# Order of SyncE's loads in a step, and the layout in which the first block's rows are turned and stored

## The diff under test

Three edits go together. In `step_loads` SyncE issues the current step's own pieces k = 3 and 4 (fields 24 to 38) before the next step's layer 0, not after. The first block's chunks are turned like all other blocks, by half-dimensions: eight transposes of 20 columns, to 20 partitions, in place of two to 80 partitions, with two copies by ScalarE in place of one, and they are stored in runs of 1 KB in place of 128 bytes. In a chunk's 512 columns the order changes with it, from dimension by sample to half by sample by eight dimensions, and so the copy `take_turned` writes with a stride, and the sum over dimensions runs over two axes. The fields stored a second time are 20, not 24; the third and fourth turn of the first block change their places.

```diff
--- before.py
+++ after.py
@@ -34,8 +34,8 @@
 TILES, SHORT_K = 20, 19
 RING_X = 32
 
-AGAIN = 24
-X0_ROWS = 1 + FIELDS + AGAIN
+AGAIN = 20
+X0_ROWS = 1 + FIELDS + 29
 
 GROUPS = {
     0: [((LAST_0, SHORT_0), OWN), ((0, 1), SHARED), ((2, 3), WHOLE), ((4,), WHOLE)],
@@ -60,7 +60,6 @@
 
 
 FIRST_GATHERS, FIRST_WIDTH = 10, 10 * DIM
-HALF_GATHERS = FIRST_GATHERS // 2
 
 
 def tiles_of(layer, wanted):
@@ -134,7 +133,7 @@
 FIRST = Section([(0, 0), (1, 0)] + steps_of([1]), plain=True)
 LOOP = Section(steps_of(range(2, 2 + STEPS)))
 
-FIRST_TURNS, FIRST_TURNS_AT = {0: 1, 3: 2, 6: 3}, {0: 1, 5: 2, 9: 3}
+FIRST_TURNS, FIRST_TURNS_AT = {0: 1, 3: 2, 8: 3}, {0: 1, 5: 2, 13: 3}
 LAST = Section(steps_of(range(2, STEPS)) + [(2, STEPS - 1)])
 assert len(LOOP.groups) % P_RING == 0 and LOOP.splits % HI_RING == 0
 
@@ -232,7 +231,8 @@
 
         h1 = sb("h1", [128, TOP1 // 128, TOP_ROWS])
         x0_sb = h1[0:2 * FIELDS].rearrange("p a b -> p (a b)")
-        first_x0_sb = h1[0:HALF_GATHERS * DIM].rearrange("p c (f g b) -> p c f g b", f=4, g=2)
+
+        first_x0_sb = [h1[32 * c:32 * c + 2 * FIRST_GATHERS].rearrange("p a b -> p (a b)") for c in range(PER_BLOCK)]
         h2 = sb("h2", [128, TOP2 // 128, TOP_ROWS])
         eye_sb = sb("eye_sb", [128, 128])
 
@@ -244,7 +244,7 @@
 
 
         own, own_last = x1, spare[:, 0, :]
-        turned, first_turned = spare, spare[0:HALF_GATHERS * DIM, 1, :]
+        turned, first_turned = spare, [spare[0:2 * FIRST_GATHERS, 1, :], x2[0:2 * FIRST_GATHERS, :]]
         top_a = spare[:].rearrange("p a (m n) -> p (a m) n", n=TOP_ROWS)
         top_b, top_c = top_a[:, 0:2, :], top_a[0:1, 2, :]
 
@@ -333,19 +333,18 @@
             def store_first_x0(c):
 
                 if c < PER_BLOCK - 1:
-                    sp.wait_ge(first_turned_taken, c + 1)
+                    sp.wait_ge(first_turned_taken, TURNS * (c + 1))
                     signal = first_stored[c]
                 else:
                     sp.wait_ge(turned_taken, TURNS)
                     signal = x0_stored
                 sp.sem_inc(waited, 1)
-                halves = first_x0_sb.rearrange("p c f g b -> p c (f g) b")
+                fours = first_x0_sb[c].rearrange("p (f n) -> p f n", f=4)
                 base = x0_dram[c:c + 1, 0:1, :]
-                for row, p, half, n in ((0, 0, 0, 8), (FIELDS + HALF_GATHERS, 0, 1, 4), (FIELDS + 1, DIM, 0, 1)):
-                    rows = HALF_GATHERS * DIM - p
+                for row, p, four, n in ((0, 0, 0, 4), (FIELDS + 1, 2, 0, 1), (FIELDS + FIRST_GATHERS, 0, 1, 2)):
                     to = bass.AP(base.tensor, base.offset + row * COLS,
-                                 [[SAMPLES, rows], [HALF_GATHERS * COLS, n], [1, SAMPLES]])
-                    sp.dma_start(to, halves[p:, c, half:half + n, :]).then_inc(signal, 16)
+                                 [[COLS // 2, 2 * FIRST_GATHERS - p], [FIRST_GATHERS * COLS, n], [1, COLS // 2]])
+                    sp.dma_start(to, fours[p:, four:four + n, :]).then_inc(signal, 16)
 
             def load_layer0(section, j, rel):
 
@@ -421,11 +420,10 @@
                     r = rel // PER_BLOCK % 2
                     load_ids(2 * j + 2 + r, r, gathered_in(r, j + 1))
                 final = section is LAST and rel == STEPS - 1
-                if not final:
-                    load_layer0(section, j, rel + 1)
                 for k, tiles in ((3, range(0, 4)), (4, range(4, 8))):
                     load_x0(section, j, rel, k, used(section, j, rel - 1, tiles))
                 if not final:
+                    load_layer0(section, j, rel + 1)
                     for k in range(3):
                         load_x0(section, j, rel + 1, k, used(section, j, rel - 1, range(8 + 4 * k, 12 + 4 * k)))
                 if section is LOOP and rel % PER_BLOCK == 2 or section is LAST and rel == 2:
@@ -559,8 +557,8 @@
                 at = rel % STEPS * SAMPLES
                 nc.vector.tensor_reduce(
                     sums[:, :, at:at + SAMPLES],
-                    direct[:, rel % 2, :, :].rearrange("p w (d b) -> p w b d", d=DIM),
-                    AX.X, ALU.add).then_inc(reduced, 1)
+                    direct[:, rel % 2, :, :].rearrange("p w (h b q) -> p w b h q", h=2, q=DIM // 2),
+                    AX.XY, ALU.add).then_inc(reduced, 1)
 
             def section_products(section, j):
                 before = Counts(section, j)
@@ -612,21 +610,21 @@
         @block.scalar
         def _(act):
             def take_first_turned(c):
-                source = first_turned[:, 0:8 * SAMPLES].rearrange("p (g f b) -> p f g b", g=2, f=4)
-                act.wait_ge(first_turned_ready if c < PER_BLOCK - 1 else turned_ready,
-                            c + 1 if c < PER_BLOCK - 1 else TURNS)
-                copy = nc.scalar.copy(first_x0_sb[:, c], source)
-                if c < PER_BLOCK - 1:
-                    copy.then_inc(first_turned_taken, 1)
-                else:
-                    copy.then_inc(turned_taken, TURNS)
+                for g in range(TURNS):
+                    if c < PER_BLOCK - 1:
+                        act.wait_ge(first_turned_ready, TURNS * c + g + 1)
+                    else:
+                        act.wait_ge(turned_ready, g + 1)
+                    to = first_x0_sb[c].rearrange("p (f b q) -> p q f b", f=4, b=SAMPLES)[:, 4 * g:4 * (g + 1)]
+                    nc.scalar.copy(to, first_turned[g].rearrange("p (q f b) -> p q f b", q=4, f=4)
+                                   ).then_inc(first_turned_taken if c < PER_BLOCK - 1 else turned_taken, 1)
 
             def take_turned(b):
                 act.wait_ge(x0_stored, stored(b - 1))
                 for g in range(TURNS):
                     act.wait_ge(turned_ready, TURNS * b + g + 1)
-                    to = x0_sb.rearrange("p (c q b) -> p q c b", c=PER_BLOCK, q=DIM // 2)[:, 4 * g:4 * (g + 1)]
-                    nc.scalar.copy(to, turned[0:2 * FIELDS, g, :].rearrange("p (q c b) -> p q c b", q=4, c=PER_BLOCK)
+                    to = x0_sb.rearrange("p (n q) -> p q n", q=DIM // 2)[:, 4 * g:4 * (g + 1), :]
+                    nc.scalar.copy(to, turned[0:2 * FIELDS, g, :].rearrange("p (q n) -> p q n", n=ROWS)
                                    ).then_inc(turned_taken, 1)
 
             def copy_own(c):
@@ -645,6 +643,9 @@
                 c = before.chunk + p.chunk
                 offset = 0 if section is FIRST else len(FIRST.phases)
                 act.wait_ge(step_done, before.steps + done + 1)
+                if section is FIRST and p.n == 1:
+
+                    act.wait_ge(turned_taken, TURNS)
                 z, b, layer = acc[:, (offset + p.n) % 2, :], bias_sb[:, p.layer:p.layer + 1], p.layer
                 if layer < 2:
                     x, kept, ready = ((x1, slice(0, KEPT), x1_ready), (x2, slice(KEPT, 128), x2_ready))[layer]
@@ -742,15 +743,13 @@
             def turn_first(c):
                 pe.wait_ge(first_gathered[c] if c < PER_BLOCK - 1 else gathered[0], FIRST_ROWS)
                 if c > 0:
-                    pe.wait_ge(first_turned_taken, c)
-                for g in range(2):
-                    at = c * FIRST_WIDTH + g * HALF_GATHERS * DIM
-                    last = nc.tensor.transpose(first_turned[:, g * ROWS:(g + 1) * ROWS],
-                                               emb[:, 0, at:at + HALF_GATHERS * DIM], eye_sb[:])
-                    if c == PER_BLOCK - 1:
-                        last.then_inc(turned_ready, 1)
-                if c < PER_BLOCK - 1:
-                    last.then_inc(first_turned_ready, 1)
+                    pe.wait_ge(first_turned_taken, TURNS * c)
+                by_dim = emb[:, 0, c * FIRST_WIDTH:(c + 1) * FIRST_WIDTH].rearrange("p (r q) -> p q r", q=DIM // 2)
+                for g in range(TURNS):
+                    for q in range(4):
+                        last = nc.tensor.transpose(first_turned[g][:, q * ROWS:(q + 1) * ROWS],
+                                                   by_dim[:, 4 * g + q, :], eye_sb[:])
+                    last.then_inc(first_turned_ready if c < PER_BLOCK - 1 else turned_ready, 1)
 
             def turn(r, n):
```

## The program it belongs to

```python
e = jnp.stack([tbl_0[ids[:, 0]], ..., tbl_38[ids[:, 38]]], axis=1)     # 2048 x 39 x 16
x0 = xk = e
for idx, (W, b) in enumerate([(w0, b0), (w1, b1), (w2, b2)]):
    z = relu(jnp.einsum('bhd,bkd,hks->bsd', x0, xk, W) + b[None, :, None])   # s = 128
    if idx != 2:
        xk = z[:, :64, :]
        direct.append(z[:, 64:, :])
    else:
        direct.append(z)
logit = jnp.sum(jnp.concatenate(direct, axis=1), axis=-1)              # 2048 x 256
h = jnp.concatenate([logit, dense_ctx], axis=1)
h = jnp.maximum(h @ W_top1 + b_top1, 0.0)
h = jnp.maximum(h @ W_top2 + b_top2, 0.0)
y = h @ W_top3
```

## The kernel as it stood

| what | value |
|---|---|
| time before, median of 3 runs (2539.12 to 2547.15) | 2544.85 us |
| the profiled execution's own time | 2548.28 us |
| its span | 2546.5 us |
| mean granted TensorE clock, share of full speed | 0.987 |
| TensorE matmuls busy | 2432.9 us (96%) |
| VectorE busy | 2124.7 us (83%) |
| GpSimd busy | 1932.9 us (76%) |
| ScalarE busy | 1192.2 us (47%) |
| mean busy share of the 16 DMA engines for SyncE's queue | 82.0% |
| first product matmul starts at | 37.88 us |
| the first chunk's two transposes, and its copy out of PSUM | 0.62 us, 0.37 us |
| VectorE's sum over the 16 dimensions of a chunk, mean of 64 | 1991 ns |

### One profiled run, no edit

How to read it: one execution, slowest core, us unless ns; L and a number is a source line. 1 busy time by engine, 2 the same in 40 slices (tenths; PEclk the granted TensorE clock), 3 DMA queues, 4 the chain that set the end, 5 groups by cost and what they waited for, 6 DMA issues and landing times.

```text
span 2546.5 us, 31591 instructions
## 1 busy us (share of the span) xinstructions
PE 2432.9 (96%) x7748; PEld 1445.1 (57%) x7748; DVE 2124.7 (83%) x1994; ACT 1192.2 (47%) x1422; POOL 1932.9 (76%) x1208
## 2 busy tenths in 40 slices
PE   3899999999999999999999999999999999999998
PEld 1356555555555555555555556655566555566564
DVE  3689887898978988799887898888897888878993
ACT  1155454454444455445454554454544554444552
POOL 7588886887868878688877888878886887865652
PEclk9899999999999999999999999999999999999998
DMA  7889997988979989788887888969988789879980
GB/s 203 207 213 212 207 213 165 219 209 202 224 168 214 222 205 213 179 209 207 219 209 182 211 210 205 223 161 223 220 207 192 194 214 208 208 175 223 213 188 0
DMA packets 295893, 507.69 MB, mean 199 GB/s; under 512 B 39371, under 2 KB 57195, under 8 KB 295419
## 3 DMA queue, kind: packets, MB, share of 16 engines
q1 hardware_dynamic: 275659, 500.06, 82.0%
q0 software_dynamic: 20000, 5.16, 1.8%
q10 hardware_dynamic: 16, 0.01, 0.0%
HBM read 496.83 MB, written 8.27 MB: 198 GB/s over the span
## 4 chain that ended last, share of the span: by engine, by line
PE 40%; POOL 24%; issue 16%; DMA 7%; SPq 7%; DVE 4%; ACT 1%; POOLq 0%; DVEq 0%; ACTq 0%
PE acc L813 21%; POOL prod_lo L467 15%; POOL emb L450 9%; PE acc L837 6%; PE acc L823 5%; PE acc L821 5%; DVE prod L599 3%; DMA ids_sb<-ids 3%; DMA x_dram<-h 2%; DMA x_rep<-x_dram 2%; SPq L386 2%; SPq L383 1%; SPq L373 1%; SPq L369 1%; ACT prod_hi L697 1%
## 5 line engine op out<-in xcount | busy, mean ns | idle before, releaser
L467 POOL TENSOR_TENSOR prod_lo<-prod,prod_hi 128x1024 fp32r<-128x1024 f32 x562 | 1331.6, 2384 | 416.0 <-ACT prod_hi L697 409.6
L599 DVE TENSOR_TENSOR prod<-x,x_rep 128x1024 f32<-128x1024 f32 x1152 | 1336.8, 1216 | 171.6 <-PE acc L837 82.1
L813 PE MATMUL acc<-prod,w_whole 128*128 128x512 f32 x2944 | 1404.1, 597 | 1.4 <-DVE prod L599 0.9
L697 ACT CAST prod_hi<-prod 128x1024 fp32r<-128x1024 f32 x562 | 589.1, 1048 | 559.6 <-DVE prod L599 423.5
L813 PEld LDWEIGHTS acc<-prod,w_whole 128*128 128x128 f32 x2944 | 558.9, 191 | 426.3 <-issue 349.4
L837 PE MATMUL acc<-prod_lo,w_hi 128*128 128x512 f32 x1316 | 637.8, 554 | 40.5 <-POOL prod_lo L467 40.2
L450 POOL DMA_INDIRECT emb<-table,ids_sb x585 | 556.8, 952 | 137.9 <-issue 117.3
L821 PE MATMUL acc<-prod_hi,w_hi 128*128 128x512 f32 x1316 | 591.1, 449 | 30.0 <-ACT prod_hi L697 29.2
L823 PE MATMUL acc<-prod_hi,w_lo 128*128 128x512 f32 x1316 | 521.7, 396 | 0.0
L837 PEld LDWEIGHTS acc<-prod_lo,w_hi 128*128 128x128 f32 x1316 | 244.9, 189 | 298.5 <-issue 211.6
L821 PEld LDWEIGHTS acc<-prod_hi,w_hi 128*128 128x128 f32 x1316 | 248.0, 188 | 147.9 <-issue 58.2
(11 more groups left out here) (46 smaller groups left out, 647.3 us busy)
## 6 DMA issues: line engine op xcount, KB each, us to landing
x_rep<-x_dram SPq DMA_DIRECT2D x576, 512.0 KB, 12.1
shifts<-x_dram SPq DMA_DIRECT2D x384, 256.0 KB, 3.7
x_rep<-x_dram SPq DMA_DIRECT2D x64, 384.0 KB, 10.3
own_last_sb<-x_dram SPq DMA_DIRECT2D x64, 256.0 KB
shifts<-x_dram SPq DMA_DIRECT2D x256, 64.0 KB
own_sb<-x_dram SPq DMA_DIRECT2D x64, 256.0 KB, 4.0
emb<-table,ids_sb POOLq DMA_INDIRECT x585
x_rep<-x_dram SPq DMA_DIRECT2D x64, 128.0 KB, 11.4
```

The costliest lines, as they stand in the source:

```text
L467: nc.gpsimd.tensor_tensor(prod_lo[:, p:p + 2, :], prod[:, p:p + 2, :], prod_hi[:, hi:hi + 2, :].bitcast(f32), ALU.subtract).then_inc(pool_ ...
L599: nc.vector.tensor_tensor(to, x.unsqueeze(1).to_broadcast([128, n, COLS]), operand, ALU.mult).then_inc(prod_ready, 1)
L697: nc.scalar.copy(prod_hi[:, hi:hi + 2, :], src).then_inc(hi_ready, 1)
L813: last = nc.tensor.matmul(z, w_whole[:, k, :], prod[:, ring + i, :], start=first and i == 0, stop=final and i == len(g.tiles) - 1)
```

## On the chip

Change in run time: +6.0%.

The changed kernel takes 2699.88 us (median of 4 runs, 2680.19 to 2714.23) against 2546.0 us before (median of 4 runs, three of them those of the page before): a ratio of 1.0604, 95% interval 1.0529 to 1.0678. It is 154 us slower. The profiled execution of the changed kernel took 2714.23 us, the longest of the four.

What follows compares the result with a forecast made beforehand. It took TensorE to bound the steady state and transfers the start: 2544.85 - 8 (low parts) - 7 (start) = 2530 us, 8 in 10 between 2510 and 2546; faster 0.63, within 0.3% 0.27, slower 0.10.

Steps and rivals of the forecast that it cites:

- later by about as much: SyncE's loads, steady state: the next layer 0 leaves later by about the 4 to 6 us that fields 24 to 38 gain.
- has most of layers 2 and 1 left to land: SyncE's loads, steady state: the later layer 0 still has most of layers 2 and 1 in which to land.
- TensorE's wait for low parts: Steady state: TensorE's largest wait, 36.6 us for GpSimd's low parts, of which 8 us were taken as gain.
- VectorE's waits for k = 3 and 4: Steady state: 89.4 us of x0 slot waits, 2.6 us on average; most should go, reaching TensorE only in part.
- The way to the other side: Layer 0 behind four more products, shifts late: 0.3 us in each of 64 steps, 2 us lost at start; about 2556 us.
- The start: First block, bounded by transfers: eight times fewer packets take 8 to 10 us off the chain; net gain 7 us.
- the longer turn: First block: eight transposes and two copies per chunk for two and one; about 2 us on chunk 0's path.
- The sum over dimensions: VectorE's sum over 16 dimensions was said to keep its size, so no gain was counted.

## Looking back

### Why the prediction was wrong

**The main cause of the measured outcome** is the order of SyncE's loads. With the order alone the kernel took 2692.34 us against 2543.22 us before; with the order put back in the changed kernel 2525.59 us. It costs 149 us there and 174 us here; the other edits gain 18 us without it and nothing with it. The loss reaches TensorE, which bounds the kernel: outside the start and the end its waits rose from 42.3 to 172.5 us, and it was busy 33 us longer in all, at a mean granted clock of 0.958 in place of 0.987. Together that is nearly the 166 us by which the span grew.

**The step that failed:** the prediction let the next step's layer 0 leave "later by about as much" as the pieces k = 3 and 4 leave earlier, 4 to 6 us, and said that it "has most of layers 2 and 1 left to land". In the step around 250 us, counted from the end of VectorE's last product of the old layer 0, k = 3 did leave 6 us earlier (2.5 in place of 8.6 us behind it). But layer 0's first shifts left 8.3 us later (8.5 in place of 0.2 us), and own_sb, the operand of layer 0 that ScalarE copies, 10.5 us later (14.5 in place of 4.1 us): first come layer 2's products that free the slots, and then the issue of the five loads of k = 3 and 4. And the prediction put no price on landing in a full queue. Before, own_sb landed 4.0 us after its issue, since the queue was nearly empty (a busy share of 0.35 from 244 to 247 us). Behind 2 MB of k = 3 and 4 it took 21 us to land. So it was there 36 us after VectorE had ended the old layer 0, where by the median landing it had been 8 us, and a step of the kernel before takes 38.4 us in the mean (64 copies of own_sb from 35.9 to 2457.9 us). The time that was left to land was used up. From 180 to 2620 us ScalarE stood 103.1 us for own_sb and VectorE 66.1 + 21.9 us for shifts, where layer 0 had been in time.

**The slack of the transfers** was not counted for the steady state. A step moves 500 MB / 64 = 7.8 MB. At the 223 GB/s of a full stretch of the kernel before (40 to 60 us) that is 35 us, and by the queue's busy share 0.82 x 2546.5 / 64 = 33 us: by this estimate 3 to 6 us of a step were free. In the changed kernel the packets of a step take 0.889 x 2712.4 / 64 = 37.7 us, because each takes 142 ns in place of 121. That goes with the order too (139 ns with the order alone, 123 ns with it put back), and it alone would take most of the free time. How much of the loss is the late start of layer 0 and how much the slower packets was not separated.

**What the prediction didn't see:** the ids, which stand behind a step's loads in program order, and which a later burst delays in the loop too. They were issued 21.5 us later (284.96 against 263.45 us), took no longer to land (a median of 15.6 us, before 16.4), and GpSimd, which turns ids into row numbers before its next low part, stood 85.1 us for them in seven waits. With these ids loaded one step sooner, the changed kernel took 2637.3 us: 63 of the 174 us came back. TensorE's wait for low parts, from which the prediction took 8 of 36.6 us, went up to 91.3 us.

**The part that held and did not pay:** most of VectorE's waits for k = 3 and 4 did go (89.4 to 26.0 us). Little of them can have reached TensorE before: it was busy 97 to 100% of each longer stretch of the steady state and waited 42.3 us there in all. What they cost was not measured by itself.

**The way to the other side** was named rightly, late shifts, but priced at 0.3 us a step. It was (2699.88 - 2525.59) / 64 = 2.7 us a step, ids included. The 2556 us given for it don't follow from its terms either: 2544.85 + 64 x 0.3 + 2 is 2566 us, or 2558 us with the 8 us for the low parts taken off.

**Whether the late start alone would do it:** when SyncE waited for the same four products of layer 2 but still sent layer 0 first, the kernel took 2760.55 us, 235 us more than without this wait. Layer 0 was then in time, and VectorE stood 421 us for x0's pieces in place of 112 us. So a start that is later by four products is enough for a loss in each step, even with layer 0 first in the queue. But it is another kernel than the changed one: there the queue ran low (of all stretches of 3 us, from 200 us to about 100 us before the end, 22% had a share under 0.5, with the order put back 13%). In the changed kernel it did not (10%): the queue was full, at a share of 1.0 or more, in 74% of them, with the order put back in 53%, and it moved less in a full one, 211 in place of 228 GB/s in the mean.

**The start:** 8 to 10 us were expected from packets of 1 KB in place of 128 bytes, less 2 us for the longer turn. With the order put back, the issue of the first block's later stores shrank (9.09 to 1.14 us, and 13.89 to 3.38 us), but the loads behind them left at 66.17 and 94.98 us, where they had left at 65.76 and 95.21 us: the stores' landing stayed on the path, 13.9 and 14.0 us in its chain of waits. What they waited for was probably the loads queued ahead, not their own packets; that is only argued from their place behind x_rep's loads. The longer turn cost 0.9 us of the 2 (the first load, own_last_sb, left at 28.19 against 27.26 us). Term of the sum: 7 us expected, about nothing measured.

**The sum over dimensions** "keeps its size", said the prediction. Its median went from 1998 to 1209 ns, 64 x 0.79 = 50 us of VectorE, and with that edit alone the kernel took 2527.31 us against 2543.15 us (ratio 0.993, 0.9907 to 0.9954). That is the whole gain of the edits beside the order, and it came from one that only followed from the layout. So VectorE's time was not all slack. In that run's profile TensorE was busy 9.0 us less and waited 8.4 us less for low and high parts from 180 to 2460 us, which is about the gain; why 50 us of VectorE come to that much was not isolated.

### What to carry to other kernels

Where one queue carries a step's transfers with little slack, the order of issue is a schedule. Here it paid to put first what could go at once, not what was needed first, and a load that had to wait for a slot, put ahead of loads that need not, cost 149 us. Price a moved load with the landing time of a full queue, and follow what stands behind it in program order, small loads such as ids above all. Before you count a wait as a gain, ask how much of it reaches the engine that bounds the kernel.

### What the runs showed of the hardware that was not expected

The same packets took longer in the new order. Share x 16 engines x span / packets gives 121 ns before, 123 ns in the changed kernel with the order put back, and 122 ns when it also waits before each layer 0. It gives 142 ns in the changed kernel, 139 ns in the kernel before with the new order alone, and 140 ns in the changed kernel with the ids a step earlier. The run with the wait has layer 0 first and the same 271469 packets; so neither the later start nor the layout does it, and what the three kernels with the slower packets share is layer 0 behind k = 3 and 4. From 261 to 282 us the changed kernel moved 163 to 207 GB/s at a share mostly above 1.0, where the kernel before moved 220 to 225 GB/s from 256 to 274 us. One stretch of each, the changed kernel first:

```profile
273.00:276.00 3.00, 3.00 (x12) 1.93 (x12) 2.99 (x5) 1.60 (x2) 2.75 (x2) 1.00 1.09 163
...
268.00:271.00 3.00, 3.00 (x11) 1.79 (x10) 3.00 (x3) 1.60 (x2) 2.95 (x2) 1.00 1.07 225
```

Why they are slower there stays open.

VectorE's sum of 1024 fp32 columns to 64 took 1998 ns when it read with a stride of 32 columns (128 bytes) and 1208 ns when 8 neighbours were innermost, both from SBUF. The Trainium skill, "SBUF — State Buffer", in the section on the DMA port swizzle, speaks of lines of 16 bytes, and of a penalty for each access that goes to a new line. The two times agree with it; the runs don't show the line's size. The new layout had a price of the same kind on ScalarE: its 30 copies of 78x512 out of PSUM, which now write every eighth column, took a median of 1212 ns in place of 584 (with the order put back and before), 19 us in all. In the trace no engine waited for them.
